# A wavelet tokenizer, state-space tower and graph-routed experts on one core: normalisation ahead of the list counts, class rows in 16-bit runs of four, token products in one pass

## The edit

The first normalisation moves ahead of `starts_dve` and `bounds_chunks`; TensorE's part of those, `places_pe`, is cut off `edges_pe` and runs behind the first transposes. Each rank block is computed one pause later, so that the fifth stands behind the last layer's normalisations. The class rows are stored with four columns interleaved, and compared in 16 bits against a table in the same order. Those who read a class row (TensorE's counting and routing, GpSimd's scaling) read it with a step of four. The columns of the wavelet maps are evacuated to 128 partitions, 32 for each of four groups, so that one product per bank replaces four. All six steps of the powers, and the convolutions, precede the counting on TensorE.

```diff
-        y2 = early[0:32, IMAGES * (SIDE + 32):IMAGES * (SIDE + 64)].rearrange("p (m b) -> p m b", b=IMAGES)
+        y2 = early[:, IMAGES * (SIDE + 32):IMAGES * (SIDE + 40)].rearrange("p (m b) -> p m b", b=IMAGES)
-        tokwd = prep_room(32, 4, 8, H)
+        tokwd = prep_room(P, 8, H)
-        tokw = prep_room(32, 4, H)
+        tokw = prep_room(P, H)
+        iota_run = prep_room(P, P * HRUN // 2).bitcast(F16).rearrange("p (c j) -> p c j", j=HRUN)
-        ohs = early[:, 0:RCOLS * P // 2].bitcast(F16).rearrange("p (j c) -> p j c", c=P)
+        ohs = early[:, 0:RCOLS * P // 2].bitcast(F16).rearrange("p (b c j) -> p b c j", c=P, j=HRUN)
+        cls_h = cw[:, 0, :].bitcast(F16)[:, 0:RCOLS]
...
+        def first_row(j):
+            return ohs[:, j // HRUN, :, j % HRUN]
...
-                    pe.matmul(bank6[:, 256:384], eye_h[:, :], ohs[:, j, :], start=(j == 0), stop=False,
+                    pe.matmul(bank6[:, 256:384], eye_h[:, :], first_row(j), start=(j == 0), stop=False,
...
+        def places_pe(pe):
+
             pe.wait_ge(cnt_ev, 2)
...
-            for g in range(4):
-                pool.tensor_tensor(tokwd[:, g, :, :], mid(tokw[:, g, :], 8), bc(pick[:, :], H), ALU.mult)
+            pool.tensor_tensor(tokwd[:, :, :], mid(tokw[:, :], 8), bc(pick[:, :], H), ALU.mult)
...
-                pool.tensor_scalar(lo_rows_[:, j, :], hi_rows[:, j, :], klo[:, c + j:c + j + 1], 0.0, ALU.mult, ALU.add)
+                pool.tensor_scalar(lo_rows_[:, j, :], hi_row(j), klo[:, c + j:c + j + 1], 0.0, ALU.mult, ALU.add)
             pool.drain()
             for j in range(RBLK):
-                pool.tensor_scalar(hi_rows[:, j, :], hi_rows[:, j, :], khi[:, c + j:c + j + 1], 0.0, ALU.mult, ALU.add)
+                pool.tensor_scalar(hi_row(j), hi_row(j), khi[:, c + j:c + j + 1], 0.0, ALU.mult, ALU.add)
...
+            v.tensor_scalar(cls_h, cls_tab[:, 0:RCOLS], -1.0, float(P), ALU.max, ALU.min)
+            v.drain()
             v.wait_ge(tok_mm, 4)
+            runs = BLK // HRUN
             for b in range(RCOLS // BLK):
-                class_rows(v, ohs[:, b * BLK:(b + 1) * BLK, :], cls_tab[:, b * BLK:(b + 1) * BLK]).then_inc(ohs_ok, 1)
+                cls = cls_h[:, b * BLK:(b + 1) * BLK].rearrange("p (b j) -> p b j", j=HRUN)
+                v.tensor_tensor(ohs[:, b * runs:(b + 1) * runs], cls.unsqueeze(2).broadcast_to([P, runs, P, HRUN]),
+                                iota_run[:, :, :].unsqueeze(1).broadcast_to([P, runs, P, HRUN]), ALU.is_equal)\
+                    .then_inc(ohs_ok, 1)
...
-            for n in range(PREP_STEPS - 1):
+            for n in range(PREP_STEPS):
                 kernel_step(act, n)
             root(act, 1)
-            kernel_step(act, PREP_STEPS - 1)
...
             for i in range(4):
-                for g in range(4):
-                    lhs = y2[:, 8 * g + 2 * i:8 * g + 2 * i + 2, :].rearrange("n q b -> n (q b)")
-                    last = pe.matmul(wide[:, i * 512:i * 512 + 512], lhs,
-                                     tokwd[:, g, :, :], start=(g == 0), stop=(g == 3))
-                last.then_inc(tok_mm, 1)
+                lhs = y2[:, 2 * i:2 * i + 2, :].rearrange("n q b -> n (q b)")
+                pe.matmul(wide[:, i * 512:i * 512 + 512], lhs, tokwd[:, :, :], start=True, stop=True)\
+                    .then_inc(tok_mm, 1)
             prep_weights(pe)
-            prep_powers(pe, 0, 4)
+            prep_powers(pe, 0, 6)
+            prep_convolutions(pe)
             edges_pe(pe)
-            prep_powers(pe, 4, 6)
-            prep_convolutions(pe)
             for r in range(LAYERS + 2):
                 transposes(pe, r)
+                if r == 0:
+                    places_pe(pe)
...
             classes_dve(v, nwide, nbig)
-            starts_dve(v)
             for i in range(4):
...
             v.drain()
+            layer_norm(v, 1, h0[:, :, :], u[:, :, :])
+            starts_dve(v)
             bounds_chunks(v)
-            layer_norm(v, 1, h0[:, :, :], u[:, :, :])
             v.wait_ge(prep_ev, PREP_STEPS - 2)
             v.tensor_copy(bank7[:, 0:P], base[:, :])
             v.drain()
-            ranks_block(v, 0)
...
-            ranks_block(v, 1)
+            ranks_block(v, 0)
             for l in range(LAYERS):
...
-                if l < 3:
-                    ranks_block(v, 2 + l)
+                ranks_block(v, 1 + l)
```

More of the change, by code:

```diff
@@ L104, in constants @@
     before = np.triu(np.ones((P, P), np.float32), 1)
-    pick = np.zeros((32, 8), np.float32)
-    pick[np.arange(32), np.arange(32) % 8] = 1
+    pick = np.zeros((P, 8), np.float32)
+    pick[np.arange(P), np.arange(P) % 8] = 1
     wave = wavelet_operator()
@@ L163, in tower @@
         before = sb("before", [P, P])
-        pick = sb("pick", [32, 8])
+        pick = sb("pick", [P, 8])
         wave = sb("wave", [SIDE, 32])
@@ L489, in tower @@
         for m, (g, gc) in enumerate(MAPS):
-            weight_dmas.append((tokw[gc * 8:gc * 8 + 8, g, :], rep(tok_W[m], 8)))
+            weight_dmas.append((tokw[32 * g + gc * 8:32 * g + gc * 8 + 8, :], rep(tok_W[m], 8)))
         for i, w in enumerate([Win] + [Dm[l] for l in range(LAYERS)] + [Wout]):
@@ L785, in clear_chunk_pe, with route_group @@
                 pe.matmul(bank6[:, c:c + P], eye_h[:, :], zero_h[:, :], start=True, stop=False, skip_group_check=True)
-        def route_group(pe, hi_rows, lo_rows_, steps):
+        def route_group(pe, hi_row, lo_rows_, steps):
             for j in range(RBLK):
-                pe.matmul(bank6[:, 0:CW + 1], hi_rows[:, j, :], steps[:, j, 0:CW + 1], start=False, stop=False,
+                pe.matmul(bank6[:, 0:CW + 1], hi_row(j), steps[:, j, 0:CW + 1], start=False, stop=False,
                           skip_group_check=True)
@@ L799, in route_pe @@
             pe.wait_ge(pos_ok, g + 1)
-            route_group(pe, ohs[:, g * RBLK:(g + 1) * RBLK, :], lo_rows[:, g % LO_RING], rank_steps[g % 2])
+            route_group(pe, lambda j: first_row(g * RBLK + j), lo_rows[:, g % LO_RING], rank_steps[g % 2])
         def route_more_pe(pe):
@@ L809, in route_more_pe @@
                         pe.wait_ge(pos_ok, i * (BIG // RBLK) + (q + 1))
-                        route_group(pe, oh[:, q, :, :], lo_rows[:, q], rank_steps[q])
+                        route_group(pe, lambda j: oh[:, q, j, :], lo_rows[:, q], rank_steps[q])
             pe.matmul(bank6[:, 0:P], eye_h[:, :], zero_h[:, :], start=False, stop=True,
@@ L930, in key_parts, with scale_rows @@
             pool.drain()
-        def scale_rows(pool, hi_rows, lo_rows_, c):
+        def scale_rows(pool, hi_row, lo_rows_, c):
             for j in range(RBLK):
-                pool.tensor_scalar(lo_rows_[:, j, :], hi_rows[:, j, :], klo[:, c + j:c + j + 1], 0.0, ALU.mult, ALU.add)
+                pool.tensor_scalar(lo_rows_[:, j, :], hi_row(j), klo[:, c + j:c + j + 1], 0.0, ALU.mult, ALU.add)
             pool.drain()
             for j in range(RBLK):
-                pool.tensor_scalar(hi_rows[:, j, :], hi_rows[:, j, :], khi[:, c + j:c + j + 1], 0.0, ALU.mult, ALU.add)
+                pool.tensor_scalar(hi_row(j), hi_row(j), khi[:, c + j:c + j + 1], 0.0, ALU.mult, ALU.add)
             pool.drain().then_inc(scaled_ok, 1)
@@ L947, in first_rows_pool @@
                 pool.wait_ge(v_used, g - LO_RING + 1)
-            scale_rows(pool, ohs[:, g * RBLK:(g + 1) * RBLK, :], lo_rows[:, g % LO_RING], g * RBLK)
+            scale_rows(pool, lambda j: first_row(g * RBLK + j), lo_rows[:, g % LO_RING], g * RBLK)
         def route_more_pool(pool):
@@ L957, in route_more_pool @@
                     for q in range(BIG // RBLK):
-                        scale_rows(pool, oh[:, q, :, :], lo_rows[:, q], q * RBLK)
+                        scale_rows(pool, lambda j: oh[:, q, j, :], lo_rows[:, q], q * RBLK)
         def chunk_pool(pool, t, first=False):
@@ L1819, in _ @@
                                ACT.Copy).then_inc(x_rows_out, 1)
[L1820 to L1823, removed]
+            for g in range(4):
+                act.wait_ge(x_cols, g + 1)
+                act.activation(y2[32 * g:32 * g + 32, :, :].rearrange("n m b -> n b m"),
+                               wide[0:32, g * 512:g * 512 + 512].rearrange("n (b m) -> n b m", m=8),
                                ACT.Copy).then_inc(x_cols_out, 1)
-            for n in range(PREP_STEPS - 1):
+            for n in range(PREP_STEPS):
                 kernel_step(act, n)
             root(act, 1)
-            kernel_step(act, PREP_STEPS - 1)
             for r in range(LAYERS + 2):
@@ L1887, in _ @@
         def _(pool):
-            pool.memset(tokw[:, :, :], 0.0)
+            pool.memset(tokw[:, :], 0.0)
             pool.memset(win2[:, :, :], 0.0)
@@ L1902, in _ @@
             pool.iota(iota_h[:, :], [[1, CW]], base=0, channel_multiplier=0, allow_small_or_imprecise_dtypes=True)
+            pool.iota(iota_run[:, :, :], [[1, P], [0, HRUN]], base=0, channel_multiplier=0,
```

(7 more changed lines are left out.)

## The computation

```python
h = tok(x)                          # 64 images 96x96: 2-level Haar maps, resized to 8x8, 7 maps @ W (7 x 64) + b
h = concat([cls_tok, h], axis=1)    # 64 x 65 tokens x 64 features = 4160 nodes
h = h + attn(layernorm(h))          # Win; 4 state-space layers (mix over tokens, gelu, norm); norm; Wout
h = h + ffn(layernorm(h))           # scores by attention over 262144 edges; top 2 of 4 experts per node
# in ffn:
e     = leaky_relu(a_src[src] + a_dst[dst])          # edges, and a loop for every node
alpha = exp(e - segment_max(e, dst)) / segment_sum
agg   = segment_sum(h[src] * alpha, dst)
w     = softmax(top_k(layernorm(agg).mean(heads), 2))
out   = sum over experts of w * (gelu(x @ W1 + b1) @ W2 + b2)
```

## Where the time went without the edit

| | |
|---|---|
| time, median of three runs | 591.41 us |
| the profiled execution's own time | 589.42 us |
| its span | 587.5 us |
| VectorE busy | 487.9 us (83%) |
| GpSimd busy | 359.1 us (61%) |
| TensorE matmuls busy | 336.8 us (57%) |
| ScalarE busy | 244.9 us (42%) |
| mean granted TensorE clock | 0.665 of full speed |
| chain that ended last | GpSimd 33%, VectorE 27%, TensorE 15%, issue 13% |

### Profiler output for the unedited kernel

The page is one execution under the profiler, slowest core; times in us unless marked ns, Lnnn a source line. Parts: engine busy times, 40 slices in busy tenths (PEclk is TensorE's granted clock), DMA queues, the critical chain, the costliest instruction groups (busy, mean ns, idle before and its releaser), DMA issues.

```text
span 587.5 us, 7988 instructions
## 1 busy us (share of the span) xinstructions
PE 336.8 (57%) x2188; PEld 261.3 (44%) x2188; DVE 487.9 (83%) x1578; ACT 244.9 (42%) x604; POOL 359.1 (61%) x551
## 2 busy tenths in 40 slices
PE   0586998846747585608789999988687300000000
PEld 0581347845647585608655655757466300000000
DVE  3997879789999989997778999999995689434886
ACT  0122011042777767657622325977894200000332
POOL 3080000399999999950037777777776778777720
PEclk9999555857959596958855555766696555555555
DMA  9600000030000000001143322222121494112111
GB/s 258 128 12 1 0 1 2 3 143 2 0 2 1 1 2 1 2 1 34 42 138 51 47 42 42 31 31 36 20 39 21 78 271 114 8 10 63 11 42 36
DMA packets 39146, 25.93 MB, mean 44 GB/s; under 512 B 33130, under 2 KB 37179, under 8 KB 37815
## 3 DMA queue, kind: packets, MB, share of 16 engines
q1 hardware_dynamic: 31047, 22.68, 14.5%
q0 software_dynamic: 6304, 2.43, 5.1%
q10 hardware_dynamic: 1744, 0.25, 0.3%
HBM read 13.99 MB, written 11.35 MB: 43 GB/s over the span
## 4 chain that ended last, share of the span: by engine, by line
POOL 33%; DVE 27%; PE 15%; issue 13%; DVEq 4%; ACT 4%; DMA 2%; POOLq 1%; ACTq 0%; SPq 0%
POOL late L915 28%; DVE oh L1224 6%; POOL key L998 5%; PE wide L1961 4%; DVE xc L890 3%; DVE s L887 2%; DVE key L1073 2%; DVE u L900 2%; PE bank L754 2%; DVE s L894 2%; DVE key L1069 2%; PE wide L737 1%; DMA late<-in_edge_index 1%; PE wide L721 1%; ACT sq L712 1%
## 5 line engine op out<-in xcount | busy, mean ns | idle before, releaser
L915 POOL DMA_INDIRECT late<-node_tab,srci x164 | 166.0, 1012 | 95.4 <-issue 95.4
L649 PEld LDWEIGHTS wide<-w,oh 128*128 128x128 f32 x264 | 51.7, 291 | 46.7 <-issue 33.8
L938 POOL TENSOR_SCALAR spread_room<-spread_room,key 128x128 f16<-128x128 f16 x160 | 70.1, 460 | 1.6 <-issue 1.6
L935 POOL TENSOR_SCALAR late<-spread_room,key 128x128 f16<-128x128 f16 x160 | 69.9, 459 | 2.0 <-issue 2.0
L555 ACT ACTIVATE spread_room<-wlin,iota 128x160 bf16<-128x160 bf16 x198 | 64.6, 420 | 0.0
L721 PE MATMUL wide<-eye,u 128*128 128x128 f32 x112 | 23.7, 395 | 66.2 <-DVE u L900 60.6
L649 PE MATMUL wide<-w,oh 128*128 128x64 f32 x264 | 57.9, 389 | 6.4 <-ACT oh L688 6.4
L640 PE MATMUL wide<-uT,w 64*128 64x512 f32 (+1 forms) x72 | 57.6, 924 | 0.0
L721 PEld LDWEIGHTS wide<-eye,u 128*128 128x128 f32 x112 | 21.0, 212 | 68.3 <-DVE u L900 55.9
L1224 DVE SCALAR_TENSOR_TENSOR oh<-iota,late,bank 128x128 f16<-128x128 f32 x160 | 43.7, 334 | 0.0
L921 POOL TENSOR_SCALAR key<-tabs 128x160 f32<-128x160 f32 x1 | 0.3, 324 | 68.2 <-PE bank L766 68.2
(11 more groups left out here) (356 smaller groups left out, 914.2 us busy)
## 6 DMA issues: line engine op xcount, KB each, us to landing
spread_room<-ye_tab SPq DMA_DIRECT2D x4, 1056.0 KB, 11.3
ye_tab<-oh SPq DMA_DIRECT2D x64, 64.0 KB
late<-node_tab,srci POOLq DMA_INDIRECT x164, 4.0
spread_room<-in_x SPq DMA_DIRECT2D x4, 576.0 KB, 10.5
late<-in_edge_index SPq DMA_DIRECT2D x2, 1024.0 KB, 6.5
tab_save<-tabs SPq DMA_DIRECT2D x1, 2048.0 KB, 6.3
scan_tab<-late SPq DMA_DIRECT2D x1, 1536.0 KB, 6.0
h<-h_tab SPq DMA_DIRECT2D x1, 1056.0 KB, 8.0
```

The lines of the kernel that those rows point to most:

```text
L649: last = pe.matmul(wide[:, (2 + b) * 512 + H * r4:(2 + b) * 512 + H * r4 + H], hidT[:, b, P * r4:P * r4 + P], w2[:, e, :], start=True, sto ...
L915: pool.indirect_dma_start(gath[:, l, :], None, node_tab, bass.IndirectOffsetOnAxis(ap=srci[:, l:l + 1], axis=0)).then_inc(signal, 16)
L935: pool.tensor_scalar(lo_rows_[:, j, :], hi_rows[:, j, :], klo[:, c + j:c + j + 1], 0.0, ALU.mult, ALU.add)
L938: pool.tensor_scalar(hi_rows[:, j, :], hi_rows[:, j, :], khi[:, c + j:c + j + 1], 0.0, ALU.mult, ALU.add)
```

## Forecast, written ahead of the run

VectorE was taken to set the time where the change acts. From 591.4 us, 18.5 saved up to the first projection's bias and 4.2 given back by the moved rank block made 577.1; predicted 577 us, range 571.5 to 585.

## On the chip

New time over old: 0.971, so faster.

The changed kernel took 574.86 us (median of four runs, 574.82 to 578.18) against 592.53 us for the kernel before on the same chip: a ratio of 0.971, 95% interval 0.968 to 0.974, or 2.6 to 3.2% faster. In microseconds that is 17 with a margin of about 2. The two profiled executions differ by less, 589.42 against 574.89 us, and their spans by 14.5 us (587.5 against 573.0); the single executions of before lie between 591.25 and 594.57 us, so the profiled one was short.

A forecast was written before the change was run, and what follows sets the result against it.

The forecast's parts named there:

- The compare at twice its rate: VectorE's class-row compare, 16-bit operands in runs of four: 11.2 us instead of 22.1, 10.5 saved after the class conversion.
- The front of the normalisation: Counts' arithmetic and wait leave the front of the first normalisation: 8.4 of 11.2 us saved; bias some 18.5 earlier.
- The rank block behind the last layer: Rank block 4 behind the last layer: about 20 us to the second square instead of 16.0, costing 4.2 us.
- GpSimd's slack of 19 us: GpSimd's scaling, 70.1 us per half, starts 11 us earlier with some 19 us slack; strided rows may cost a little.
- The token products: TensorE's token products shrink from 26.06 us to about 7; its preparation ends near 90 and doesn't hold the counts.
- The way to the other side: GpSimd's strided scaling takes 30%, 42 us, longer and the compare keeps its old rate: 600 us; chance of slower 0.05.
- a compare that alone stays slow: Case where only VectorE's class-row compare stays slow: the kernel takes 587 us; no separate chance given.

## Review

### Why the prediction was right

The forecast was 577 us, 14.3 less than before; measured were 574.9 us, 15.5 to 19 less, 14.5 between the two profiled executions. The main cause is the one that it named. VectorE's path up to the first projection got shorter: the bias of the first projection starts at 122.66 us instead of 142.15. Two things do that, and each is worth little without the other. The compare of the class rows takes 11.44 us instead of 22.11, and the first normalisation no longer stands behind the counts and the list arithmetic. With the fast compare alone, in the old order, the kernel took 584.7 us against 590.5 before, and VectorE waited 8.74 us for TensorE's counts, against 2.78 before; with the new order alone it took 586.5 us. At the copy of the node table, behind which nothing is changed, the two parts alone bring 4.7 and 3.6 us and both together 15.6; of the 7.3 us that exist only together, 6.0 are the longer wait for the counts that the new order spares the fast compare.

That the total fits is partly luck. Up to that copy the terms measured 19.5 and 2.0 us saved, 5.5 given back, and 0.4 lost between VectorE's last output and the copy; the forecast had 18.5 saved and 4.2 given back. Its errors cancel in part, and the largest, in GpSimd's load, stayed just short of costing more.

- **The compare at twice its rate: right.** Forecast 11.2 us, measured 11.44 us for ten instructions, plus 0.3 us for the classes' conversion. What was saved is 10.4 us, forecast were 10.5. VectorE: DVE Perf Modes in the Trainium skill, section "What auto-detection actually checks", says that a two-source operation takes the doubled mode if every tensor is 16-bit with step 1; the trace agrees, with 2284 ns for one instruction before and 1217 after. The 16 bits and the runs of four came together, and no run separates them.
- **The front of the normalisation: right.** Forecast were 18.5 us in all up to the bias, measured 19.5. From the end of the compare to the normalisation's sums it was 11.2 us before and 2.5 after. The terms add up to more than the forecast took from them: 10.5 and 8.4 are 18.9, and a projection that ends 10 us after the normalisation, where the bias came 10.5 us after it before, is another half. Two kernels that differ from the changed one on GpSimd alone (its second set interleaved too, and its key parts moved ahead) had the bias at 124.4 and 124.8 us, with a granted clock of 0.50 instead of 0.91 from 113 to 117 us; so a microsecond or two of the 19.5 can be chance.
- **The layers themselves: not forecast.** From the bias to the transposes behind the last layer it took 2.0 us less (21.5 earlier against 19.5). The four stretches from the bias or a normalisation's output to the next addition from TensorE's banks sum to 56.9 us before and 55.8 after; the longest of before, 15.46 us, had TensorE on the chain at a granted clock of 0.67, where the same stretch after had 0.84 and 14.55 us. The rest isn't accounted for.
- **The rank block behind the last layer: mechanism right, mis-sized.** Forecast was a return of 4.2 us. From the last layer's output to the output of the next normalisation it took 21.0 us before and 26.5 after, 5.5 more; with the new order alone it was 5.0 more. In the forecast, the 16.0 us from the start of the transposes to the second square became about 20 us of VectorE's work. The step that was off counted that work from the start of the transposes and left out the 2.2 us in which VectorE still writes the normalisation's output: its sums of the squares began 22.4 us after the transposes, against 17.0 before.
- **GpSimd's slack of 19 us: what it had to bear was mis-sized, and it was all used.** The forecast had GpSimd's scaling start 11 us earlier, near 101 us, and strided rows cost it "a little". It started 4.6 us earlier: the counting ended at 107.5, as TensorE needs 116 ns for an interleaved row at the full clock and 56 for a packed one. And its two sets took 152.5 us busy instead of 140.0, nearly all of it in the set that writes interleaved rows (82.3 instead of 70.1). The 6.4 us of start and the 12.5 us of work are 18.9 us, the whole slack. The last group of rows ended at 267.6 us instead of 258.7, and the transposes that feed the node table began at 271.9, 1 us after VectorE's output for them stood. Two runs show how narrow that was: with the second set of rows interleaved too, GpSimd ended 8.6 us later and the kernel took 583.3 us, about 10 us more; with GpSimd's key parts moved ahead it ended 4.9 us earlier, the transposes waited for VectorE, and the kernel got no faster (577.2 us), though VectorE itself was 2.2 us later in that run. That this error cost only about 1 us was luck.
- **The token products: right.** Their shrinking was said to keep TensorE's preparation from holding the counts, with 7 us for them and an end of the preparation near 90 us; measured were 3.7 us, from 26.1, and 84.9. They fell to less than a quarter, since all of them now ran at a granted clock of 1.00, where the mean had been 0.53. With the old products put back, and all of the preparation still ahead of the counting, counting started 18.5 us later and the kernel took 596.2 us, more than before the change.
- **The way to the other side did not come.** It needed GpSimd's scaling of strided rows 42 us longer and a compare at its old rate; GpSimd did slow, by 12.5 us, and the compare did not stay slow. For a compare that alone stays slow the forecast had 587 us; the kernel with the new order and the old class rows, which comes nearest to that, took 586.5.

### What to carry to other kernels

A faster instruction is worth what the next wait leaves of it: here the compare's 10.7 us brought 4 to 6 us of time until the work that waits for its result by way of TensorE was moved behind work that does not. When a layout is changed for one engine's sake, price every reader and writer of it on the other engines, reads and writes apart, and subtract that from their slack before calling the slack safe. Work that seems to bring nothing where it stands (TensorE's token products, with 56.2 us of waiting for VectorE behind them) can be what lets a later stage start in time.

### What the runs showed of the hardware

A moving operand of 16-bit elements with a step of four takes away what the full clock gives TensorE. The timeline of the changed kernel near 99 us, then that of the kernel before near 108 us, both at a granted clock of 1.00:

```profile
98.72 1.57 PE L759 MATMUL bank<-spread_room,eye_h 128*128 128x128 f16 x12
```

```profile
107.80 1.39 PE L754 MATMUL bank<-spread_room,eye_h 128*128 128x128 f16 x22
```

Twelve interleaved rows take 1.57 us, 22 packed ones 1.39. Less the length of the last one (0.29 and 0.22 us) that is one row in 116 ns against one in 56. At a clock of 0.50 it is 117 (11 rows in 1.46 us) against 107 ns (12 in 1.49). As the stationary operand, in the routing, the same interleaved rows cost almost nothing: the median load took 113 ns instead of 96, and the product behind it 248 ns in both kernels.

GpSimd pays for a write with a step of 8 bytes (372 to 558 ns for one instruction) and hardly for such a read (372 to 379 ns). GPSIMD Engine Reference in the Trainium skill, section "Performance pitfalls for Q7 kernels", puts its read penalty above 8 bytes; the reads here, at exactly 8, agree.

GpSimd also loses time to VectorE. The timeline of the changed kernel, 139 to 144 us, both engines (two windows of it):

```profile
139.06 2.64 DVE L2074 TENSOR_TENSOR u<-u,sq 128x1024 f32<-128x1024 f32 x2
139.14 3.15 POOL L941 TENSOR_SCALAR late<-spread_room,key 128x128 f16<-128x128 f16 x3
141.77 2.35 DVE L893 TENSOR_REDUCE s<-u 128x33 f32<-128x2112 f32 x1
...
141.91 2.12 POOL L941 TENSOR_SCALAR late<-spread_room,key 128x128 f16<-128x128 f16 x6
```

While VectorE adds two tensors in SBUF, GpSimd gets through three instructions in 3.15 us; under the reduction, with one, through six in 2.12 us. A group of 16 therefore takes 5.6 us undisturbed and up to 9.8 disturbed. SBUF — State Buffer in the Trainium skill, section "Who interferes with whom", says that a VectorE instruction with two SBUF inputs contends with GpSimd's reads, and that reductions never do; the trace agrees. VectorE pays too: with GpSimd's key parts moved ahead, its compare took 12.25 us instead of 11.44 with five GpSimd instructions beside it, and the first of those 1.24 us instead of 0.33.
